# Rebuilding the head of a mixture-of-experts kernel: x in two transfers, gate work moved on TensorE, new order on VectorE and ScalarE

### What is the reference?

```python
var = jnp.mean(x * x, axis=-1, keepdims=True)
xn = rms_w * (x * jax.lax.rsqrt(var + EPS))
gate = xn @ wg_W + wg_b + (genre_embed @ gg_W + gg_b)
gate_w = jax.nn.softmax(gate, axis=-1)
topk_w, topk_i = jax.lax.top_k(gate_w, TOP_K)          # TOP_K = 2
cw = jnp.sum(jax.nn.one_hot(topk_i, E, dtype=x.dtype) * topk_w[..., None], axis=-2)
h1 = jax.nn.relu(jnp.einsum('bsh,ehm->bsem', x, W1) + b1)      # 128 -> 256
h2 = jax.nn.relu(jnp.einsum('bsem,emn->bsen', h1, W2) + b2)    # 256 -> 256
out_e = jnp.einsum('bsen,enh->bseh', h2, W3) + b3              # 256 -> 128
x = x + jnp.einsum('bseh,bse->bsh', out_e, cw)
# then x + a quaternion rotation of x, per channel group: one 128x128 matrix `mix`
```

### What was edited?

The first batch of x comes in two transfers, one from each issuing engine, and the gate's weights come in a small transfer of their own; the transfer of all small operands goes three places later. VectorE makes the scaled gate weights (GpSimd did). The warm-up has seven matmuls. The gate of batch 0 stands ahead of layer 1 of unit 0, the gate of batch 1 in the middle of layer 2 of unit 0. The high part of the first chunk of unit 0 is made by VectorE from PSUM, and ScalarE takes the next chunk; VectorE's low parts of weights and x change places, one small instruction replaces two, and GpSimd's reciprocal root stands ahead of part of its rotation work.

```diff
--- before.py
+++ after.py
@@ -53,7 +53,7 @@
 W3_AT = [3 * M, 3 * M + H]
 W_COLS = 3 * M + MC * H
 W_HALF = W_COLS // 2
-WARM_UP = 9
+WARM_UP = 7
 PLAIN = 2
 RAW, SPLIT = 4, 3
 
@@ -89,6 +89,7 @@
         x_sq = sb("x_sq", [P, T, H])
         zero = sb("zero", [P, 1], BF16)
         sm = sb("sm", [P, SMALL_COLS])
+        gate_w = sb("gate_w", [P, 1 + E])
         gr = sb("gr", [B * (G + 2), 1 + B * E])
         bias = sb("bias", [P, E, 2 * MC])
 
@@ -168,6 +169,8 @@
         ident = small_at("ident")
 
         x_in = [sem(f"x_in{b}") for b in range(B)]
+        x_half_in = sem("x_half_in")
+        gate_w_in = sem("gate_w_in")
         x_tok_in = [sem(f"x_tok_in{b}") for b in range(B)]
         w0_in = [sem(f"w0_in{i}") for i in range(3)]
         small_in = sem("small_in")
@@ -205,6 +208,7 @@
         w_lo_done = sem("w_lo_done")
         l1_done = sem("l1_done")
         h1_act = sem("h1_act")
+        h1_hi_0_done = sem("h1_hi_0_done")
         h1_lo_done = sem("h1_lo_done")
         l2_done = sem("l2_done")
         plain_act = sem("plain_act")
@@ -236,13 +240,18 @@
         def chunk_count(u, c):
             return MC * u + c + 1
 
+        def act_count(u, c):
+
+            return 2 * chunk_count(u, c) - 1
+
         @block.sync
         def _(sp):
-            sp.dma_start(xT[:, 0, :], x_t[:, 0, :]).then_inc(x_in[0], 16)
-            sp.dma_start(sm[:, :], small).then_inc(small_in, 16)
+            sp.dma_start(xT[:, 0, 0:S // 2], x_t[:, 0, 0:S // 2]).then_inc(x_in[0], 16)
+            sp.dma_start(gate_w[:, :], small[:, 0:1 + E]).then_inc(gate_w_in, 16)
             sp.dma_start(w_raw[0][:, M:W_HALF], weights[0, :, M:W_HALF]).then_inc(w0_in[1], 16)
             sp.dma_start(bias[:, 0, :], biases[0]).then_inc(bias0_in, 16)
             sp.dma_start(w_raw[0][:, W_HALF:], weights[0, :, W_HALF:]).then_inc(w0_in[2], 16)
+            sp.dma_start(sm[:, :], small).then_inc(small_in, 16)
             sp.dma_start(x_tok[:, 0:TB, :], tokens[:, 0:TB, :]).then_inc(x_tok_in[0], 16)
             sp.dma_start(x_tok[:, TB:T, :], tokens[:, TB:T, :]).then_inc(x_tok_in[1], 16)
             sp.dma_start(gr[:, :], gate_rows).then_inc(gr_in, 16)
@@ -306,8 +315,6 @@
             nc.gpsimd.memset(b3_raw[:, :], 0.0).then_inc(b3_zeroed, 1)
             nc.gpsimd.memset(cw_parts[:, :].bitcast(F32), 0.0).then_inc(parts_zeroed, 1)
             pool.wait_ge(small_in, 16)
-            nc.gpsimd.tensor_scalar(wg_s[:, :], small_at("wg_W"), small_at("rms_w"), 1.0, ALU.mult, ALU.mult).then_inc(wg_ready, 1)
-
             qr, ql = small_at("q_right"), small_at("q_left")
             tt(q_sq[:, 0:QC], qr, qr, ALU.mult)
             then(tt(q_sq[:, QC:QC + 2], ql, ql, ALU.mult))
@@ -318,6 +325,9 @@
             then(tt(q_norm[:, :], q_sum[:, :], minus_half[:, 0:2], ALU.pow))
             then(tt(q_scale[:, :], q_norm[:, 0:1], q_norm[:, 1:2], ALU.mult))
             then(tt(q_scale[:, :], q_scale[:, :], small_at("gate"), ALU.mult))
+
+            pool.wait_ge(rms_step, 4)
+            tt(rinv[:, :], ms[:, :], minus_half[:, :], ALU.pow).then_inc(rinv_done, 1)
 
             then(tt(right[:, :], qr, small_at("right_sign"), ALU.mult))
             then(tt(turned[:, :, :], small_at("left_sign").rearrange("p (i k) -> p i k", k=QC),
@@ -330,9 +340,6 @@
             then(tt(rot[:, :, :], small_at("channel").unsqueeze(1).to_broadcast([P, QC, QD]),
                     coef[:, :].unsqueeze(2).to_broadcast([P, QC, QD]), ALU.mult))
             tt(mix[:, :], rot[:, :, :].rearrange("p i d -> p (i d)"), ident, ALU.add).then_inc(mix_done, 1)
-
-            pool.wait_ge(rms_step, 5)
-            tt(rinv[:, :], ms[:, :], minus_half[:, :], ALU.pow).then_inc(rinv_done, 1)
 
             lo_b3 = slice(STACK[1], STACK[1] + E)
             pool.wait_ge(b3_in, 16 * len(STACK))
@@ -356,7 +363,7 @@
                     act.wait_ge(l3_done, 2 * (e - SPLIT) + 2)
                 fn(w_hi[i][:, cols], w_raw[e % RAW][:, cols], ACT.Copy).then_inc(w_hi_done, 1)
 
-            def layer1_out(u, c):
+            def layer1_h(u, c):
                 e, b = divmod(u, B)
                 ps = ps_unit1 if u == 1 else ps1
                 if u == 0:
@@ -367,9 +374,17 @@
                 if u >= 2:
                     act.wait_ge(h1_lo_done, chunk_count(u - 2, c))
                 fn(h1[b][:, c, :], ps[c][:, :], ACT.Relu, bias=bias[:, e, c:c + 1]).then_inc(h1_act, 1)
+
+            def layer1_hi(u, c):
+                e, b = divmod(u, B)
+                ps = ps_unit1 if u == 1 else ps1
                 if u >= 2:
                     act.wait_ge(l2_done, chunk_count(u - 2, 1))
                 fn(h1_hi[b][:, c, :], ps[c][:, :], ACT.Relu, bias=bias[:, e, c:c + 1]).then_inc(h1_act, 1)
+
+            def layer1_out(u, c):
+                layer1_h(u, c)
+                layer1_hi(u, c)
 
             def layer2_out_plain(u, m):
                 e, b = divmod(u, B)
@@ -392,6 +407,7 @@
                 fn(plain[u][:, :], acc[u % B][:, :], ACT.Copy).then_inc(plain_out, 1)
 
             act.dma_start(w_raw[0][:, 0:M], weights[0, :, 0:M]).then_inc(w0_in[0], 16)
+            act.dma_start(xT[:, 0, S // 2:], x_t[:, 0, S // 2:]).then_inc(x_half_in, 16)
             act.dma_start(xT[:, 1, :], x_t[:, 1, :]).then_inc(x_in[1], 16)
 
             act.wait_ge(w0_in[0], 16)
@@ -400,12 +416,14 @@
             fn(x_hi[:, 1, :], xT[:, 1, :], ACT.Copy).then_inc(x_hi_1_done, 1)
             act.wait_ge(w0_in[1], 16)
             fn(w_hi[0][:, M:W_HALF], w_raw[0][:, M:W_HALF], ACT.Copy).then_inc(w_hi_done, 1)
-            layer1_out(0, 0)
-            layer1_out(0, 1)
+            layer1_h(0, 0)
+            layer1_h(0, 1)
+            layer1_hi(0, 1)
             weight_hi(0, 1)
             layer1_out(1, 0)
+            layer1_h(1, 1)
             weight_hi(1, 0)
-            layer1_out(1, 1)
+            layer1_hi(1, 1)
             act.wait_ge(x_tok_in[1], 16)
             fn(x_sq[:, TB:T, :], x_tok[:, TB:T, :], ACT.Square).then_inc(x_sq_1_done, 1)
             layer2_out_plain(0, 0)
@@ -466,7 +484,9 @@
 
             def layer1_low(u, c):
                 b = u % B
-                dve.wait_ge(h1_act, 2 * chunk_count(u, c))
+                dve.wait_ge(h1_act, act_count(u, c))
+                if (u, c) == (0, 0):
+                    dve.wait_ge(h1_hi_0_done, 1)
                 tt(h1_lo[b][:, c, :], h1[b][:, c, :], h1_hi[b][:, c, :].bitcast(F32), ALU.subtract).then_inc(h1_lo_done, 1)
 
             def layer2_low_plain(u, m):
@@ -501,13 +521,21 @@
                 dve.wait_ge(base_step[b], 2 * e + 1)
                 tt(base[b][:, :], plain[u][:, :], xT[:, b, :] if e == 0 else base[b][:, :], ALU.add).then_inc(base_step[b], 1)
 
+            first_x, rest_x = slice(0, S // 2), slice(S // 2, S)
+            dve.wait_ge(gate_w_in, 16)
+            nc.vector.tensor_scalar(wg_s[:, :], gate_w[:, 1:], gate_w[:, 0:1], 1.0, ALU.mult, ALU.mult).then_inc(wg_ready, 1)
             dve.wait_ge(x_in[0], 16)
-            nc.vector.tensor_copy(x_hi[:, 0, :], xT[:, 0, :]).then_inc(x_hi_0_done, 1)
-            dve.wait_ge(x_hi_0_done, 1)
+            nc.vector.tensor_copy(x_hi[:, 0, first_x], xT[:, 0, first_x]).then_inc(x_hi_0_done, 1)
+            dve.wait_ge(x_half_in, 16)
+            nc.vector.tensor_copy(x_hi[:, 0, rest_x], xT[:, 0, rest_x]).then_inc(x_hi_0_done, 1)
+            weight_lo(0, 0)
+            dve.wait_ge(x_hi_0_done, 2)
             tt(x_lo[:, 0, :], xT[:, 0, :], x_hi[:, 0, :].bitcast(F32), ALU.subtract).then_inc(x_lo_done, 1)
-            weight_lo(0, 0)
             dve.wait_ge(x_hi_1_done, 1)
             tt(x_lo[:, 1, :], xT[:, 1, :], x_hi[:, 1, :].bitcast(F32), ALU.subtract).then_inc(x_lo_done, 1)
+            dve.wait_ge(bias0_in, 16)
+            dve.wait_ge(h1_act, 1)
+            nc.vector.tensor_scalar(h1_hi[0][:, 0, :], ps1[0][:, :], bias[:, 0, 0:1], 0.0, ALU.add, ALU.max).then_inc(h1_hi_0_done, 1)
             weight_lo(0, 1)
             layer1_low(0, 0)
             dve.wait_ge(x_tok_in[0], 16)
@@ -517,14 +545,12 @@
             dve.wait_ge(rms_step, 1)
             nc.vector.tensor_reduce(ssq[:, 0:TB], x_sq[:, 0:TB, :], AX.X, ALU.add).then_inc(rms_step, 1)
             layer1_low(1, 0)
-            dve.wait_ge(rms_step, 2)
-            nc.vector.tensor_scalar(ms[:, 0:TB], ssq[:, 0:TB], 1.0 / H, RMS_EPS, ALU.mult, ALU.add).then_inc(rms_step, 1)
             weight_lo(1, 3)
             layer1_low(1, 1)
             dve.wait_ge(x_sq_1_done, 1)
             nc.vector.tensor_reduce(ssq[:, TB:T], x_sq[:, TB:T, :], AX.X, ALU.add).then_inc(rms_step, 1)
-            dve.wait_ge(rms_step, 4)
-            nc.vector.tensor_scalar(ms[:, TB:T], ssq[:, TB:T], 1.0 / H, RMS_EPS, ALU.mult, ALU.add).then_inc(rms_step, 1)
+            dve.wait_ge(rms_step, 3)
+            nc.vector.tensor_scalar(ms[:, :], ssq[:, :], 1.0 / H, RMS_EPS, ALU.mult, ALU.add).then_inc(rms_step, 1)
             layer2_low_plain(0, 0)
             layer2_low_plain(0, 1)
 
@@ -627,9 +653,11 @@
```

(59 more changed lines are left out.)

### What does the profiler show before the change?

How to read it: one execution, slowest core, us unless ns; L and a number is a source line. 1 busy time by engine, 2 the same in 40 slices (tenths; PEclk the granted TensorE clock), 3 DMA queues, 4 the chain that set the end, 5 groups by cost and what they waited for, 6 DMA issues and landing times.

```text
span 104.1 us, 1375 instructions
## 1 busy us (share of the span) xinstructions
PE 98.0 (94%) x430; PEld 77.1 (74%) x430; DVE 79.1 (76%) x131; ACT 76.2 (73%) x135; POOL 12.2 (12%) x30
## 2 busy tenths in 40 slices
PE   6999999998999999999999999999999999999480
PEld 2388888876888888888888788878886888765370
DVE  0459887996585979797979797997979797977720
ACT  3299999999999798878676785939586767644050
POOL 5088885000000000000000000000000000000000
PEclk9999999999999999999999999999999999999999
DMA  2999940000049999796000000000000000000016
GB/s 53 327 325 261 329 167 2 0 6 0 8 114 323 408 319 412 208 279 235 0 0 0 0 0 0 0 0 0 0 0 0 6 0 3 0 0 0 0 31 171
DMA packets 6639, 10.37 MB, mean 100 GB/s; under 512 B 1657, under 2 KB 4305, under 8 KB 6633
## 3 DMA queue, kind: packets, MB, share of 16 engines
q1 hardware_dynamic: 6344, 9.90, 29.5%
q10 hardware_dynamic: 288, 0.39, 1.1%
HBM read 9.67 MB, written 0.62 MB: 99 GB/s over the span
## 4 chain that ended last, share of the span: by engine, by line
DVE 44%; ACT 28%; PE 16%; issue 9%; DVEq 0%; POOL 0%; ACTq 0%; POOLq 0%
DVE z L483 15%; DVE h_lo L489 11%; DVE h_lo L470 10%; ACT h_hi L388 7%; ACT h L369 6%; ACT h_hi L372 6%; PE acc L699 4%; ACT z L380 3%; DVE w_lo L465 3%; ACT h_hi L383 3%; DVE plain L497 3%; DVE base L502 2%; PE ps L618 2%; PE ps L620 2%; PE ps L619 2%
## 5 line engine op out<-in xcount | busy, mean ns | idle before, releaser
L388 ACT ACTIVATE h_hi<-z 128x512 fp32r<-128x512 f32 x24 | 15.2, 633 | 17.9 <-DVE z L483 17.8
L618 PE MATMUL ps<-h_hi,w_hi 128*128 128x512 f32 x64 | 25.2, 394 | 0.1
L619 PE MATMUL ps<-h_lo,w_hi 128*128 128x512 f32 x64 | 25.1, 392 | 0.0
L620 PE MATMUL ps<-h_hi,w_lo 128*128 128x512 f32 x64 | 24.9, 390 | 0.0
L470 DVE TENSOR_TENSOR h_lo<-h,h_hi 128x512 fp32r<-128x512 f32 x32 | 22.1, 690 | 3.5 <-ACT h_hi L372 3.4
L372 ACT ACTIVATE h_hi<-ps,bias 128x512 fp32r<-128x512 f32 x32 | 22.8, 713 | 0.0
L369 ACT ACTIVATE h<-ps,bias 128x512 f32<-128x512 f32 x32 | 22.6, 706 | 0.2 <-PE ps L711 0.2
L489 DVE SCALAR_TENSOR_TENSOR h_lo<-z,h_hi 128x1024 fp32r<-128x1024 f32 x12 | 14.7, 1226 | 9.3 <-ACT h_hi L388 9.3
L483 DVE SCALAR_TENSOR_TENSOR z<-ps,bias,cw_all 128x512 f32<-128x512 f32 x24 | 17.8, 745 | 0.0
L618 PEld LDWEIGHTS ps<-h_hi,w_hi 128*128 128x128 f32 x64 | 12.0, 188 | 3.3 <-DVE h_lo L470 0.6
L618 PE MATMUL acc<-h_hi,w_hi 128*128 128x512 f32 x32 | 12.7, 397 | 1.7 <-DVE h_lo L489 1.7
(11 more groups left out here) (97 smaller groups left out, 96.5 us busy)
## 6 DMA issues: line engine op xcount, KB each, us to landing
cw_all<-cw_dram SPq DMA_DIRECT2D x8, 512.0 KB, 6.5
w_raw<-weights SPq DMA_DIRECT2D x7, 512.0 KB, 6.0
x_tok<-x SPq DMA_DIRECT2D x2, 256.0 KB, 5.1
out<-out_sb SPq DMA_DIRECT2D x4, 128.0 KB, 1.9
xT<-x_t SPq DMA_DIRECT2D x1, 256.0 KB, 3.4
xT<-x_t ACTq DMA_DIRECT2D x1, 256.0 KB, 4.0
w_raw<-weights SPq DMA_DIRECT2D x1, 256.0 KB, 4.5
w_raw<-weights ACTq DMA_DIRECT2D x1, 128.0 KB, 3.6
```

Source lines behind the costliest of these rows:

```text
L388: fn(h2_hi[u % B][:, m, :], z2[u % B][:, m, :], ACT.Relu).then_inc(h2_hi_done, 1)
L618: mm(out_ps, hi_w, hi_x, start=start, stop=False)
L619: mm(out_ps, hi_w, lo_x, start=False, stop=False)
L620: return mm(out_ps, lo_w, hi_x, start=False, stop=stop)
```

### How long did it take before?

| | |
|---|---|
| median of 3 runs | 105.67 us (105.39 to 106.93) |
| the profiled execution's own time | 105.86 us |
| its span | 104.1 us |
| TensorE matmul busy | 98.0 us (94%) |
| TensorE weight load busy | 77.1 us (74%) |
| VectorE busy | 79.1 us (76%) |
| ScalarE busy | 76.2 us (73%) |
| GpSimd busy | 12.2 us (12%) |
| TensorE busy, 0 to 5 us / 5 to 20 us | 4.12 us / 15.00 us |
| ScalarE busy, 5 to 20 us | 14.48 us |
| VectorE busy, 5 to 20 us | 12.47 us |

### What was predicted before the run?

TensorE was taken as the bound, busy 98.0 of 104.1 us; the head was to end 0.05 to 0.4 us ahead and routing about 0.3 us earlier, so some 0.3 us should survive: 105.4 us, range 104.6 to 106.3.

### Faster or slower?

The kernel now needs 1.3% more time.

The changed kernel takes 107.47 us (107.39 to 107.56, 4 runs), the kernel before 105.61 us (105.39 to 106.93) beside it: ratio 1.0132, 95% interval 1.0079 to 1.0185. The change makes the kernel slower, by 1.4 us if the ratio is taken of 105.6 (the medians are 1.9 us apart).

What follows compares the result with a forecast made beforehand.

Steps and rivals of the forecast that it cites:

- The gate of batch 0 was to run while TensorE waits for x and weights: Head, TensorE: batch 0's gate, put at 0.89 us, leaves the busy stretch and runs where the warm-up ended at 4.90.
- Smaller early transfers and a new order were to end the first chunk 0.3 us sooner: Head, layer 1 of unit 0: first chunk ends 0.3 us sooner; ScalarE starts it at about 6.1 instead of 6.45.
- From the start of ScalarE's first copy to the end of VectorE's first low part it was to take 2.5 us: Unit 0: ScalarE's copy ends at 6.8, then VectorE's high part 0.7, low weights 0.42, low part 0.69: 8.6 us.
- the rest of the head takes 3.8 us from there: TensorE from 8.65 us: half of layer 2 (1.4), gate of batch 1 with bias (1.03), other half (1.4).
- the forecast 12.5: TensorE reaches layer 1 of unit 2 at 12.5 us instead of 12.55, 0.05 to 0.4 us ahead.
- With two warm-up matmuls fewer the clock might rise later and the first products run at half rate, 106.9 us: TensorE's first products: six slower by 0.2 us each, about 1.2 us; no own chance, slower by over 2% got 0.02.
- The routing was to come 0.3 us earlier, so that some 0.3 us survive: Transpose, which waited 0.37 us for routing: the root input comes about 0.3 us earlier, so some 0.3 us should survive.

### Why was the prediction wrong?

The prediction was 105.4 us, 0.2 us faster than before, with a range of 104.6 to 106.3; the changed kernel took 107.47 us, a ratio of 1.0132 (1.0079 to 1.0185). What made it slower is that the first low part of unit 0, for which layer 2 of unit 0 waits on TensorE, is begun by VectorE at 9.66 us instead of 7.75, so that layer 1 of unit 2 begins at 14.45 us instead of 12.55. TensorE is the bound and is packed from there on, and what it loses in the head it keeps: the span grew from 104.1 to 105.3 us. The main cause is that ScalarE's first copy of a finished product starts 1.4 us later (7.86 us, 6.45 before): the gate was put ahead of the first product, x of batch 1 landed 1.3 us later and held ScalarE, and in the traced execution the first products ran at the lower clock. With x in one transfer, nine warm-up matmuls and the gate behind the first products, the ratio was 1.0010 (0.9975 to 1.0045). Point by point:

- **The gate of batch 0 was to run while TensorE waits for x and weights.** This step failed. The gate's operands arrive with the product's, not before them: the scaled gate weights were begun at 3.63 us and x at 3.77, and the gate ran from 4.01 to 5.70, ahead of the first product. With the gate behind layer 1 and nine warm-up matmuls the first product started at 4.39. The gate was not taken out of the chain; it went from behind the first products, where ScalarE and VectorE work beside it, to ahead of them, where all wait for it. Its price shows where x came in one transfer: with the gate ahead the ratio was 1.0063 (1.0035 to 1.0091), with the gate behind 1.0010 (0.9975 to 1.0045), half a per cent, in intervals that overlap a little and on two chips, while the first product moved from 5.83 to 5.08 us. (The gate itself was put at 0.89 us, worked out as a remainder; its row before gives 7.23 - 6.42 = 0.81.)
- **Smaller early transfers and a new order were to end the first chunk 0.3 us sooner, so that ScalarE's first copy starts at 6.1 us instead of 6.45.** This step failed, in its sign too: the copy started at 7.86, and the transfer of batch 1's x, on which it hangs through ScalarE's order, was in no term of the prediction. The first part is true, the first product's data came up to 0.9 us sooner (first weights 2.7 us after their issue, 3.6 before). But the second half of x went into ScalarE's queue ahead of batch 1's x, which was issued at 1.64 instead of 1.15 us and landed at 6.4 instead of 5.2: 0.49 us of the delay is the later issue, the rest is 0.8 us more on the way. ScalarE works in order and stands at that x (2.61 us idle); the first copy is behind it and could not start before about 7.3. With nine warm-ups and two transfers the ratio was 1.0131 (1.0075 to 1.0187), with one transfer 1.0063: about half of the loss is the late x of batch 1. The intervals overlap a little, and the two ran on different chips, but the traces agree: TensorE's wait of 1.74 us for the low part of batch 1 went away when that x landed at 4.96 us. The Trainium skill, page "DMA: Bandwidth & Descriptors", section "Issuing engines are not separate DMA queues", says that transfers run on the same 16 DMA engines whichever engine starts them, and that issuing on several saves only the time to start them. The trace agrees in kind: batch 0's x was complete at 1.15 + 2.6 = 3.75 us instead of 0.72 + 3.4 = 4.1, and batch 1's came 1.3 us later for those 0.4.
- **From the start of ScalarE's first copy to the end of VectorE's first low part it was to take 2.5 us.** Right: 7.86 to 9.66 + 0.69 = 10.35 is 2.49 us. Right too that this chain ends TensorE's wait ahead of layer 2, and that the rest of the head takes 3.8 us from there (3.96 measured). Since the chain starts 1.76 us later than forecast, its end is 1.95 us later than the forecast 12.5.
- **With two warm-up matmuls fewer the clock might rise later and the first products run at half rate, 106.9 us.** This was named as the strongest way to the slower side, and it did happen in the traced execution: products 0.43 us apart up to 8.84 us, the 1.2 GHz level. There it was the last limit by a little: ScalarE was through with batch 1's x at 7.42 us and waited 0.44 us more for the slow product. But lifting it alone does not bring the time back: with nine warm-up matmuls the products were 0.23 us apart from the start, and the ratio was 1.0131 against 1.0132, since the late x of batch 1 then held the same chain. That the two came out equal is in part chance, as that x landed at 6.96 us in the traced execution with nine and at 6.48 in the one with seven; within the intervals the clock may be worth up to half a per cent. The slow clock and the late x were two limits side by side, and lifting one showed the other. The Trainium skill, page "TensorE: Matmul & The Clock Gate", section "Wait — 56ns, not 53.3ns?", gives 426.7 ns between two cold matmuls of 512 columns and 215.7 ns between two warm ones; the trace agrees with the first (0.43 us) and shows 0.23 for the second.
- **The routing was to come 0.3 us earlier, so that some 0.3 us survive.** Right in kind: the wait of 0.37 us ahead of the transpose is gone. In all seven kernels with the whole new order on VectorE and ScalarE the span ends 90.8 us behind the start of layer 1 of unit 2, before it was 104.1 - 12.55 = 91.55. That is 0.7 us back, more than forecast, and the reason why 1.90 us in the head are 1.2 in the span. Where the 0.3 us beyond the transpose come from was not traced to one place.
- **Left out: the time outside the span.** The prediction put it at nothing. It grew from 1.76 us to 2.09 in the profiled executions, 0.3 of the 1.5 us between them. It went back to 1.77 to 1.85 us in the one variant in which ScalarE again made the high part of the first chunk, and stayed at 2.09 to 2.21 in all others on the changed kernel. So it comes with VectorE's high part or with what goes along with it (a semaphore and its waits, ScalarE's order); which of these, and by what mechanism, is open.

What is left of the change with x in one transfer, nine warm-ups and the gate behind layer 1 is the new order, and it balances: a span of 104.0 us against 104.1, and 0.3 us more outside it.

### What carries over to other kernels?

Before work is moved "into the shadow" ahead of the first product, compare when its own operands arrive with when the product's arrive: if they land together, the moved work is in front of everything. In a head in which one engine works in order, look at what stands behind each transfer in its list, not only at the transfer that is made smaller; a transfer that is put ahead in a queue makes the next one late. When two limits end near the same time, a trace shows the one that ended last, and a run with that one lifted shows the other; where the second varies from execution to execution, one trace of each does not price them.

### What did the runs show of the hardware that was not expected?

- TensorE's granted clock in the profile reads 1.00 for 0 to 5 us and for 5 to 10 us of the changed kernel, where matmuls of 512 columns start 0.43 us apart. The distance of starts shows the clock's level, that column does not:

```profile
0.00:5.00 5.00, 4.13 (x12) 1.89 (x13) 1.37 (x5) 1.70 (x2) 1.42 (x8) 1.00 0.58 163
5.00:10.00 5.00, 5.00 (x16) 3.95 (x16) 2.23 (x5) 2.92 (x6) 2.09 (x8) 1.00 1.04 311
```

- Seven warm-up matmuls up to 4.04 us left the clock at its lower level until 8.84 in one traced execution, with short gate matmuls behind them, and in three others (kernel before, gate behind, one transfer) it was up by the second product or sooner. What decides it, no run here shows.
- The eight gate matmuls cost 0.81 us at the higher level (4.18 to 4.99) and 1.69 at the lower (4.01 to 5.70): they follow the clock although each has only 8 columns, and so do their weight loads (188 to 193 ns each in the kernel before, 286 to 333 ns in the changed kernel).
- One VectorE instruction, with its semaphore and ScalarE's order around it, went along with 0.3 us outside the traced span, in every execution of seven kernels (2.09 to 2.21 us, against 1.75 to 1.87 without).
- When x of batch 1 lands varies from execution to execution, 6.25 to 7.07 us with the same transfers, and 4.7 to 5.2 where it is second in its queue.
